# Products of zeros on TensorE while a pipeline of layers fills

**Trace summary.** One profiled execution on the slowest core, in us unless ns is written; L12 is line 12 of the kernel. 1 busy time (PEld: TensorE's weight loads), 2 busy tenths in 40 slices (PEclk: granted clock), 3 DMA queues, 4 the chain that ended last, 5 costly groups with the idle time before them and its releaser, 6 DMA issues.

```text
span 680.2 us, 18640 instructions; the slowest of 8 cores (667.0 to 680.2 us)
## 1 busy us (share of the span) xinstructions
PE 609.5 (90%) x7589; PEld 407.8 (60%) x7599; DVE 471.8 (69%) x988; ACT 416.3 (61%) x806; POOL 324.8 (48%) x244
## 2 busy tenths in 40 slices
PE   7397888789999989996899999999999999999875
PEld 3153554446566576644677677777667766776564
DVE  4776645586774524558578687788888888888753
ACT  4422132369789922255577777778887777777751
POOL 1243201330220010059377766777877777878702
PEclk9679989999999999997788888889999999999796
DMA  8306000071211000009423344323344442222020
GB/s 220 99 2 228 1 0 1 8 246 39 62 34 32 2 1 0 1 8 245 103 59 91 89 122 113 101 64 98 98 123 122 113 122 67 57 66 49 20 56 12
DMA packets 22404, 50.52 MB, mean 74 GB/s; under 512 B 4208, under 2 KB 5232, under 8 KB 21808
## 3 DMA queue, kind: packets, MB, share of 16 engines
q1 hardware_dynamic: 22320, 49.34, 27.3%
HBM read 27.22 MB, written 0.20 MB: 40 GB/s over the span
## 4 chain that ended last, share of the span: by engine, by line
PE 30%; DVE 13%; POOL 5%; issue 4%; ACT 4%; DVEq 0%; POOLq 0%; ACTq 0%
PE banks L1839 9%; DVE lay_qk L2048 4%; PE banks L1916 4%; PE banks L1845 3%; PE banks L1898 3%; PE banks L1859 3%; POOL lay_turned L2158 2%; PE banks L1874 2%; POOL lay_rnorm L2175 2%; DVE lay_qk L2022 2%; PE banks L1850 2%; PE banks L1854 2%; DVE lay_qk L2042 1%; DVE lay_hidden L2080 1%; ACT L489 1%
## 5 line engine op out<-in xcount | busy, mean ns | idle before, releaser
L1839 PE MATMUL banks<-lay_weights,layers_xT 128*128 128x512 f32 x216 | 118.5, 652 | 2.9 <-ACT lay_raw L1946 1.3
L2175 POOL TENSOR_TENSOR lay_rnorm<-lay_norm,constants_sb 128x16 f32<-128x16 f32 x36 | 106.2, 2950 | 1.5
L2158 POOL TENSOR_TENSOR lay_turned<-lay_raw,lay_table 128x1024 f32<-128x1024 f32 x35 | 83.9, 2398 | 13.7 <-ACT lay_raw L1946 13.1
L116 POOL TENSOR_TENSOR norm_rstd<-norm_veps,constants_sb 128x2 f32<-128x2 f32 x18 | 12.4, 703 | 124.3 <-DVE norm_veps L97 124.3
L489 ACT ACT_TABLE_LOAD x45 | 57.7, 1283 | 4.5 <-PEq L59 1.7
L1946 ACT ACTIVATE lay_raw<-banks 128x512 f32<-128x512 f32 x72 | 42.5, 591 | 17.9 <-PE banks L1839 17.7
L2048 DVE TENSOR_TENSOR lay_qk<-lay_qk,lay_rnorm 128x1024 f32<-128x1024 f32 x36 | 47.4, 1317 | 3.9 <-DVE lay_x_mlp L2070 3.2
L1845 PE MATMUL banks<-constants_sb,lay_qk 128*128 128x128 f32 x288 | 44.4, 291 | 5.3 <-DVE lay_qk L2048 5.3
L1202 DVE TENSOR_REDUCE att_max<-banks 128x1 f32<-128x384 f32 (+3 forms) x48 | 28.9, 602 | 28.9 <-PE banks L1075 27.4
L1839 PEld LDWEIGHTS banks<-lay_weights,layers_xT 128*128 128x128 f32 x216 | 37.6, 207 | 18.4 <-issue 15.0
L513 PE MATMUL banks<-zeros 128*128 128x512 bf16 x174 | 46.7, 403 | 1.9 <-DVE zeros L231 1.2
(11 more groups left out here) (334 smaller groups left out, 1376.0 us busy)
## 6 DMA issues: line engine op xcount, KB each, us to landing
lay_v_blocks<-lay_v SPq DMA_DIRECT2D x132, 130.0 KB, 2.4
lay_weights<-layers SPq DMA_DIRECT2D x30, 313.5 KB, 5.1
lay_weights<-layers SPq DMA_DIRECT2D x15, 313.0 KB, 3.9
weights_later_sb<-weights_later SPq DMA_DIRECT2D x1, 3787.5 KB, 14.1
weights_sb<-weights SPq DMA_DIRECT2D x1, 2828.5 KB, 12.7
lay_weights<-layers SPq DMA_DIRECT2D x1, 2820.0 KB, 13.8
att_queries<-att_rotated SPq DMA_DIRECT2D x28, 64.0 KB, 2.0
att_keys<-att_rotated SPq DMA_DIRECT2D x26, 64.0 KB, 2.0
```

Of the source, the lines that this page charges most:

```text
L1839: mm = e.matmul(out[:], xT[:, at(n) * P:(at(n) + 1) * P], W(n, "qkv")[:, 512 * c:512 * (c + 1)], start=True, stop=True)
L2158: e.tensor_tensor(halves(lb.part[:, part_of[what]]), halves(lb.raw[:, part_of[what]])[:, :, ::-1], sin.unsqueeze(1).to_broadcast([P, H7, 2 ...
L2175: e.tensor_tensor(lb.rn[:, k, h], lb.norm2[:, k, h], half.to_broadcast([P, H7]), ALU.pow).then_inc(s[f"rnorm_ready_{what}"], 1)
```

**Starting point.**

- time, median of 3: 675.56 us (672.58 to 684.35)
- profiled execution: 681.93 us, span 680.2 us (core 4, the slowest; fastest 667.0 us)
- granted clock, mean of a core: 0.920 (core 4) to 0.965 (core 2)
- TensorE busy: 609.5 us (90% of the span)
- VectorE, ScalarE, GpSimd busy: 471.8, 416.3, 324.8 us
- chain that ended last: TensorE 30% of the span, VectorE 13%, GpSimd 5%, waiting for nothing shown 4%
- first and last projection of the layers (core 4): 296.7 and 645.6 us

**Computes.**

```python
def attn_layer(x, Wqkv, qs, ksc, Wo):            # 16 heads of 64, window 32
    q, k, v = split(x @ Wqkv)
    q = l2norm(q) * qs; k = l2norm(k) * ksc
    q = q * cos * scale + rotate_half(q) * sin * scale
    k = k * cos / scale + rotate_half(k) * sin / scale
    return local_attention(q, k, v) @ Wo          # softmax over 64 keys per block
for i in range(6):
    x = attn_layer(shift_tokens(x), ...) + x
    x = ffn_layer(shift_tokens(x), ...) + x       # layernorm, a * gelu(gate), W2
```

**Change tried.**

`AHEAD` now names six items of the first two tiles and gives each a number of products of zeros. A new function looks an item up by its name, half and tile. `fill` calls it after its wait for a free bank and before the item's own waits; `scores` and `values` call it after `wait_pair` and before they wait for what they read.

```diff
-AHEAD = {}
+AHEAD = {"rk0:1": 5, "kT0:0": 5, "S1:0": 5, "V0:0": 4, "V1:0": 3, "U1:0": 2}
...
+            def warm(item, bank):
+
+                what, i, n = item
+                half = i if what in ("rk", "rq", "kT", "qT", "v", "S", "T", "V", "U") else ""
+                keep_warm(e, zeros, bank, AHEAD.get(f"{what}{half}:{n}", 0))
+
             def fill(slot):
                 what, i, n = slot
                 out = bank(slot)
                 wait_free(e, slot)
-                keep_warm(e, zeros, out, AHEAD.get(f"{what}{i}", 0))
+                warm(slot, out)
...
                 wait_pair(u, "S")
+                warm(("S", i, n), banks[:, SLOTS])
                 wait_read(e, ("kT", i, n))
...
                 wait_pair(u, "V")
+                warm(("V", i, n), banks[:, SLOTS])
                 wait_read(e, ("T", i, n))
```

**Estimate beforehand.** TensorE was taken to bound the layers' pipeline fill, waiting and then running at clock 0.50. Cost 2.0 + 0.3 less clock gain 3.0 gave about -0.7 us: 674.8 us, range 669 to 681.

**Outcome.** Run time stayed within half a per cent, down by 0.41%.

The changed kernel takes 673.91 us (median of 20 executions), the kernel before 676.17 us in the same comparison; the ratio is 0.9959, with a 95% interval of 0.9939 to 0.9979. That is about 2.8 us faster, small and clear of noise. The range held it and the direction was as forecast, but 0.7 us was forecast. Those of the changed kernel span 666.7 +- 0.2 us (138 of them).

A forecast was written before the change was run, and what follows sets the result against it.

The forecast's parts named there:

- The range: Whole kernel: 669 to 681 us around 674.8 us, since three runs of the kernel before span 672.58 to 684.35.
- the direction: Whole kernel: faster, by about 0.7 us, a tenth of a per cent; within 2% given 0.95.
- The step that failed: Five products before tile 1's last key projection delay it, partly hidden: 0.3 us cost, the last two groups included.
- The price of products placed after a wait: Second scores and first values: 5 + 4 products paid in full, 2.0 us at full clock, 4.0 us at half.
- The five ahead of the turn of tile 0's keys: Products of the first keys run before the wait for the rotated keys (1.43 us) and mostly fill it.
- The gain of the clock: TensorE's work after the second wait, at clock 0.50 before: 4.4 us back if the clock holds, some 3 us expected.
- The strongest way to the other side: Idle 2.63 us stays before the second scores' products, clock falls, products run at half: 4.0 + 0.6 - 0.5, about 680 us.

**Why the prediction was right or wrong.**

- **The main cause.** The gain comes first from the order in which VectorE and GpSimd start, as VectorE's product stands still while GpSimd's, begun before it, runs. The first five products delay ScalarE's copies by about 1 us, so GpSimd's rotation of tile 1's queries starts 0.60 us after VectorE's product for tile 1's keys, and no longer 0.82 us before it; that product falls from 2.90 to 1.22 us and everything behind it on VectorE, the first maxima included, comes sooner. Call the fill the stretch from the release of tile 1's last key projection to tile 2's first projection, and undisturbed a core whose mean clock was 0.945 or more. With these five products alone the second scores started after 8.2 to 8.5 us instead of 10.04, the fill was 3.1 us shorter (24.9 against 28.0) and undisturbed cores ended 2.7 +- 0.4 us sooner; the whole change was measured at 2.8 us (ratio 0.9959). With the other nineteen products alone the product took 3.39 us, the fill was 0.8 us longer and the cores ended 1.0 +- 0.3 us later. With no product of zeros at all, and GpSimd made to wait for VectorE, the fill was 1.9 us shorter and they ended 1.6 +- 0.4 us sooner.
- **What the clock has to do with it.** Of the 3.1 us that the first five products save, 1.6 lie ahead of the second scores: 1.1 us is the order by itself (8.93 us with GpSimd made to wait, on the three cores whose first turns ran at half clock), and 0.5 us comes of these turns at full clock, by which VectorE starts its product earlier. The other 1.5 us lie behind: with a wait of 1.51 us and not 2.63 ahead of the second scores, the granted clock stayed at 1.00 for 13 us or more on five of the eight cores, where it had fallen after 9 us on every undisturbed core before. So part of the gain is the clock after all, but mostly as a consequence of the order. How the 1.5 us divide was not taken apart, nor was it settled whether the five products or chance kept the first turns at full clock (all eight cores with them; five of eight with GpSimd made to wait and no product).
- **The step that failed** is the one that said of the five products ahead of the key projection that they "delay it, partly hidden", and booked 0.3 us of cost for them together with the last two groups. The delay is there, but it was followed to TensorE only, and not on through ScalarE to what GpSimd starts. Its sign was wrong and it was the largest term: about 3 us of gain. The 2.63 us wait for the first scores less their maximum was taken as given, too, and it was 1.51 us as soon as the order was right. The trace of before had the hint: on core 4, where VectorE and GpSimd started together (both at 311.94), the product took 1.22 us and TensorE waited 1.51 us, against 2.90 and 2.63 us on core 0.
- **The price of products placed after a wait**, forecast as 0.23 us each, paid in full, was right: with the first five alone the second scores start after 8.46 us on most cores, with all 24 after 9.55, so the five there cost 1.09 us, and from the second scores to the first values the four add 0.96 us (3.65 against 2.69 where the clock held), 2.05 us where 2.0 was forecast. On two of the eight cores the clock fell while the five ran, and they cost 1.7 us. With the first five left out they ran at half clock for 2.27 us, as the estimate of 0.45 each said, and the second scores came 2.1 us later. The five ahead of the turn of tile 0's keys did fill a wait, as forecast: the first scores start after 5.8 us on most cores with and without them.
- **The gain of the clock**, forecast as 3 us, is a real effect and was not the gain. On six of the eight cores the clock was 1.00 through the whole fill, and from the turned outputs to tile 2's projection the stretch fell from 8.8 to 7.6 us on average. But with the first five products alone that part takes 8.5 us and the whole fill is as short, 24.92 against 24.73, and the undisturbed cores span the same, 666.7 +- 0.3 against 666.7 +- 0.2 us: what the other nineteen give back by the clock, they cost in front of the second scores and the first values. The forecast set 3 us of gain by the clock against 2 us of products; with the order right the nineteen move the fill by 0.2 us. Even that is the wait inside the second values (1.16 us on average with the first five alone, 0.19 us with all): less that wait, the nineteen make the fill 0.8 us longer.
- **The strongest way to the other side**, in which the long wait stays, the clock falls in it and the products run at half speed, is just what happened when the first five products were left out: a wait of 3.10 us and 2.27 us of products. Its time was put too high: that kernel's cores ended 1.0 us later and not 4. It came about only with the wrong order; in the changed kernel the wait was 1.51 us.
- So the direction and the range were right, and the size (0.7 us) too small by a factor of four. That the sign came out right is in part luck: it was forecast from a gain by the clock and a cost that cancel, and the term that made the gain stood on the cost side.

**What to carry to other kernels.**

Where an engine waits, look at how long the instruction that it waits for takes against its usual time, and compare the same line on all cores: 2.90 us on six cores and 1.22 on two, in one profile, said more here than the wait did. A filler on one engine shifts when the others start, so follow its delay to the last engine that it reaches. If an order is what helps, a wait can set it too; here that gave 1.6 of the 2.7 us, so try both. Fillers behind the wait that holds the engine are paid in full; they win only if what they speed up afterwards is longer.

**What the runs showed of the hardware.**

- VectorE's product with two operands in the on-chip memory seems not to share time with GpSimd's, but to stand still. Before, core 0: GpSimd started at 311.48 and needs 2.35 us for each of its two products when alone (4.69 us for both, with GpSimd made to wait for VectorE), so its first ends near 313.8; VectorE's product, begun at 312.30, ended at 315.20, which leaves 1.4 us after that point, near its 1.22 us alone. Begun 0.48 us earlier it ended at the same time: 7.54 us after the start of the fill, begun at 4.15, with nineteen products; 7.53, begun at 4.63, before. GpSimd's two then took 5.92 us, 1.23 more than alone, which is one product of VectorE. The Trainium skill, "SBUF — State Buffer", section "SBUF: two separate sides", says that VectorE and GpSimd share a pair of ports as an exclusive lock and that the one that starts first has it for the whole instruction; the traces here agree, in both directions (2.90 and 3.39 us for VectorE when second, 5.17 us for GpSimd's two when it was second by 0.60).
- The length of the wait in front did not decide alone whether TensorE's clock fell. With the first five products alone every core waited 1.51 us ahead of the second scores. On five cores the clock was 1.00 until 13.3 us or later in the fill, on three it fell to 0.50 after 8.7 to 8.9 us, just behind that wait. Before, with a wait of 2.63 us, it fell in the wait on all six undisturbed cores. With the five alone, core 2 (wait until 313.67) and then core 4 (until 317.66); columns: stretch, its length, busy time of TensorE, its weight loads, VectorE, ScalarE, GpSimd, then the granted clock, DMA share and GB/s:

```profile
310.00:314.00 4.00, 2.15 (x77) 1.36 (x75) 3.47 (x5) 3.12 (x6) 4.00 (x2) 1.00 1.04 345
314.00:318.00 4.00, 2.88 (x137) 2.21 (x136) 3.67 (x6) 1.55 (x4) 4.00 (x4) 1.00 0.99 279
318.00:322.00 4.00, 1.50 (x65) 1.11 (x65) 1.52 (x2) 0.55 (x1) 4.00 (x2) 0.60 1.07 213
...
314.00:318.00 4.00, 2.15 (x76) 1.36 (x74) 3.47 (x5) 3.12 (x6) 4.00 (x2) 1.00 0.97 258
318.00:322.00 4.00, 3.27 (x134) 2.55 (x133) 3.25 (x4) 1.39 (x3) 4.00 (x4) 0.51 0.98 297
```

- Inside the second values TensorE often stood still for 0.3 to 3.1 us without a wait that the profile shows, at different products in kernels with more instructions (the 27th of 64 before, the 22nd with five products more, the 11th with nineteen, the 6th with all). The traces show what it waited for: a packet of 16 KiB on the queue that the profile calls "instruction". Core 0 before, TensorE's timeline and that queue in the window 324.3 to 325.7 (packets, MB, share of 16 engines):

```profile
324.21 0.67 PE L1916 MATMUL banks<-lay_v_blocks,lay_probT 64*32 64x65 f32 x26 [0.78 <-ACT lay_probT L1986]
327.25 0.89 PE L1916 MATMUL banks<-lay_v_blocks,lay_probT 64*32 64x65 f32 x38 [2.37 <-issue]
...
q8 instruction: 1, 0.02, 5.8%
```

  Over the eight profiles, 47 of the 64 cores have the standstill, and on every one it ended 1.2 to 1.8 us after such a packet had landed. On the other 17 the packet had landed at least 1.3 us before TensorE came to that product, on the 47 at most 1.4 us before. So these are instructions that came late. In the changed kernel the packet landed 13.4 to 14.6 us into the fill on seven cores and TensorE came to the place after 16.0 us or later, so there was nothing to wait for; on core 0 it landed after 16.2 us. With the first five products alone TensorE was there after 13.8 to 15.4 us and stood still on six of eight cores. What sets the time at which the packet lands (13.4 to 20.0 us into the fill) stays open. It is worth about 1 us of the 3.3 us by which the fill was shorter in that one profile.
